# The first sparse attention layer takes its 32 tiles in a mixed order

## What was changed

The first sparse layer takes its tiles in the order `ORDER1`. By their slots the tiles are then 2, 2, 15, 2, 8, 8, 2, 7, 7, 1, 6, 6, 1, 6, then five of 5, six of 4 and seven of 3. Their places in the rings are computed anew from that order. Loads of index tables, masks and the stores of the rows use the tile's own number. The second attention layer keeps its order.

```diff
-PLACE1 = placed2([(c + 2) * ROW for c in CAPS], RING1, SPARE1)
+ORDER1 = [26, 27, 0, 28, 1, 2, 29, 3, 4, 30, 5, 6, 31] + list(range(7, 26))
+CAPS1 = [CAPS[o] for o in ORDER1]
+PLACE1 = placed2([(c + 2) * ROW for c in CAPS1], RING1, SPARE1)
...
             def block_of(t):
-                at, n = PLACE1[t][0], (CAPS[t] + 1) * ROW
+                at, n = PLACE1[t][0], (CAPS1[t] + 1) * ROW
...
-                        sp.dma_start(x2[t * P:(t + 1) * P, :], x2b[t % XB]).then_inc(S[X_OUT[t % XB]], 16)
+                        sp.dma_start(rows(x2, ORDER1[t]), x2b[t % XB]).then_inc(S[X_OUT[t % XB]], 16)
...
-                    gather(pool, ring_at(at + CAPS[t] * ROW, WHOLE), own1, tabw[:, t, 2 * SLOTS:2 * SLOTS + 1], N - 1, lane(S, "own_in", t), False)
-                    for k in range(CAPS[t]):
-                        gather(pool, block[:, k, :], rows1, tabw[:, t, k:k + 1], 2 * N - 1, lane(S, "kv_in", t), True)
+                    gather(pool, ring_at(at + CAPS1[t] * ROW, WHOLE), own1, tabw[:, ORDER1[t], 2 * SLOTS:2 * SLOTS + 1], N - 1, lane(S, "own_in", t), False)
+                    for k in range(CAPS1[t]):
+                        gather(pool, block[:, k, :], rows1, tabw[:, ORDER1[t], k:k + 1], 2 * N - 1, lane(S, "kv_in", t), True)
...
```

More of the change, by code:

```diff
@@ L1192, in sync @@
                         sp.wait_ge(S["x_ready"], t + 1)
-                        sp.dma_start(x2[t * P:(t + 1) * P, :], x2b[t % XB]).then_inc(S[X_OUT[t % XB]], 16)
+                        sp.dma_start(rows(x2, ORDER1[t]), x2b[t % XB]).then_inc(S[X_OUT[t % XB]], 16)
                     if t >= 2:
                         sp.wait_ge(S["q2_ready"], t - 1)
-                        sp.dma_start(q2[(t - 2) * P:(t - 1) * P, :], qo[(t - 2) % QB]).then_inc(S["q_out%d" % ((t - 2) % QB)], 16)
+                        sp.dma_start(rows(q2, ORDER1[t - 2]), qo[(t - 2) % QB]).then_inc(S["q_out%d" % ((t - 2) % QB)], 16)
                 for k in range(XB):
@@ L1224, in total @@
                     pe.matmul(bank, ident, x, start=True, stop=False)
-                    for k in range(CAPS[t] + 1):
-                        mm = pe.matmul(bank, ident, block[:, k, D:2 * D], start=False, stop=(k == CAPS[t]))
+                    for k in range(CAPS1[t] + 1):
+                        mm = pe.matmul(bank, ident, block[:, k, D:2 * D], start=False, stop=(k == CAPS1[t]))
                     mm.then_inc(S["summed"], 1)
@@ L1328, in product @@
                 def product(t):
-                    n = CAPS[t] + 1
+                    n = CAPS1[t] + 1
                     keys = block_of(t)[1][:, :, 0:D]
                     q = asked(t).rearrange("p (o n) -> p o n", o=1).to_broadcast([P, n, D])
-                    dve.wait_ge(lane(S, "kv_in", t), landed(t, lambda v: CAPS[v]))
+                    dve.wait_ge(lane(S, "kv_in", t), landed(t, lambda v: CAPS1[v]))
                     dve.wait_ge(S["queried"], t + 1)
@@ L1380, in body @@
                     front.wait()
-                    front(dve.tensor_tensor(lg3, lg3, negb[:, t, 0:n].rearrange("p (s o) -> p s o", o=1).to_broadcast([P, n, H]), ALU.add))
+                    front(dve.tensor_tensor(lg3, lg3, negb[:, ORDER1[t], 0:n].rearrange("p (s o) -> p s o", o=1).to_broadcast([P, n, H]), ALU.add))
                     if paired:
@@ L1389, in body @@
                     front(dve.tensor_tensor(pk3, lg3, l_max.rearrange("p (o h) -> p o h", o=1).to_broadcast([P, n, H]), ALU.is_equal))
-                    front(dve.scalar_tensor_tensor(out=tabw[:, t, 0:n - 1], in0=tabf[:, t, SLOTS + 1:SLOTS + n], scalar=-1.0e-24,
+                    front(dve.scalar_tensor_tensor(out=tabw[:, ORDER1[t], 0:n - 1], in0=tabf[:, ORDER1[t], SLOTS + 1:SLOTS + n], scalar=-1.0e-24,
                                              in1=block[:, 0:n - 1, 2 * D:2 * D + 1].rearrange("p s o -> p (s o)"),
```

## What the kernel has to compute

```python
Q, K, V = x @ WQ.T, x @ WK.T, x @ WV.T            # per head, 8 heads of 32
attn = einsum('hqd,hkd->hqk', Q, K) * SCALING + (Q @ we.T + be)
attn = softmax(attn + where(adj > 0, 0.0, -inf))
hard = (attn == max(attn, axis=-1)) / HEADS
out = einsum('hqk,hkd->hqd', hard, V)
x = layernorm(x + out)
```

## The kernel as it stood

| what | before |
|---|---|
| time, median of 3 runs | 1045.78 us (1044.35 to 1049.6) |
| the profiled execution's own time | 1049.03 us |
| its span | 1047.2 us |
| TensorE (matmul) busy | 801.8 us, 77% |
| VectorE busy | 692.3 us, 66% |
| GpSimd busy | 435.6 us, 42% |
| ScalarE busy | 338.7 us, 32% |
| first layer's gathers, first and last start | 431.5 and 661.4 us |
| second layer's first gather | 688.6 us |

### Profiler output for the unedited kernel

One profiled execution on the slowest core, in us unless ns is written; L12 is line 12 of the kernel. 1 busy time (PEld: TensorE's weight loads), 2 busy tenths in 40 slices (PEclk: granted clock), 3 DMA queues, 4 the chain that ended last, 5 costly groups with the idle time before them and its releaser, 6 DMA issues. The chain is left out here.

```text
span 1047.2 us, 14762 instructions
## 1 busy us (share of the span) xinstructions
PE 801.8 (77%) x4416; PEld 530.0 (51%) x4416; DVE 692.3 (66%) x2178; ACT 338.7 (32%) x938; POOL 435.6 (42%) x436
## 2 busy tenths in 40 slices
PE   6979999999999997227787889845666677643884
PEld 5735555555555453116665667624444445432763
DVE  4687778888888833367888899804654556741475
ACT  0513333234332343000112223324443444421375
POOL 1400000000000066777777777257777777730000
PEclk9989999999999998559899999967888988986987
DMA  8666787867873132556888989543479644415012
GB/s 282 68 71 114 120 136 119 135 129 126 128 128 87 62 114 90 152 168 197 243 267 270 279 296 299 171 144 115 120 140 178 162 133 151 137 50 183 1 66 95
DMA packets 77950, 155.15 MB, mean 148 GB/s; under 512 B 13041, under 2 KB 41715, under 8 KB 77872
## 3 DMA queue, kind: packets, MB, share of 16 engines
q0 software_dynamic: 31200, 95.35, 43.8%
q1 hardware_dynamic: 46672, 58.87, 16.3%
HBM read 184.28 MB, written 34.77 MB: 209 GB/s over the span
## 5 line engine op out<-in xcount | busy, mean ns | idle before, releaser
L495 PE MATMUL ps<-s_region,s_adj 128*128 128x512 f16 x1024 | 244.2, 382 | 0.0
L1136 POOL DMA_INDIRECT s_region<-x,s_region x143 | 150.2, 1050 | 69.4 <-issue 42.4
L495 PEld LDWEIGHTS ps<-s_region,s_adj 128*128 128x128 fp8e4 x1024 | 98.4, 98 | 115.3 <-issue 20.4
L1490 PE MATMUL ps<-s_region,s_cf 128*128 128x256 f32 x350 | 104.0, 457 | 63.5 <-ACT s_region L1522 63.5
L1136 POOL DMA_INDIRECT s_region<-rows,s_region x133 | 133.6, 1004 | 43.4 <-issue 40.3
L1548 DVE CUSTOM_DVE_ANT_0 ps<-s_region 128x256 f32<-128x256 f32 x175 | 69.0, 457 | 104.3 <-DMA s_region<-x,s_region 103.9
L293 POOL DMA_DIRECT2D s_adj<-in_adj_tiles x32 | 17.4, 543 | 263.2 <-PE ps L422 233.5
L1490 PEld LDWEIGHTS ps<-s_region,s_cf 128*128 128x128 f32 x350 | 75.9, 228 | 90.3 <-ACT s_region L1522 62.7
L1522 ACT ACTIVATE s_region<-s_region 128x256 f32<-128x256 f32 x175 | 73.3, 496 | 1.0
L1226 PE MATMUL ps<-s_region,s_cf 128*128 128x256 f32 x266 | 68.6, 412 | 0.0
L1334 DVE TENSOR_TENSOR s_region<-s_region,ps 128x1280 f32<-128x1280 f32 (+8 forms) x24 | 39.1, 1631 | 39.0 <-DMA s_region<-rows,s_region 36.8
(11 more groups left out here) (243 smaller groups left out, 1588.3 us busy)
## 6 DMA issues: line engine op xcount, KB each, us to landing
s_adj<-in_adj_tiles POOLq DMA_DIRECT2D x38, 512.0 KB, 8.7
rows<-s_region SPq DMA_DIRECT2D x32, 264.0 KB, 2.5
s_region<-in_xx SPq DMA_DIRECT2D x32, 256.0 KB, 5.5
rows<-s_region SPq DMA_DIRECT2D x32, 256.0 KB, 3.2
s_region<-yst SPq DMA_DIRECT2D x4, 1032.0 KB, 9.2
s_adj<-in_xT SPq DMA_DIRECT2D x4, 1024.0 KB, 9.2
x<-s_comb SPq DMA_DIRECT2D x32, 128.0 KB, 4.2
q<-s_weights SPq DMA_DIRECT2D x32, 128.0 KB, 4.5
```

What stands on the lines that cost most here:

```text
L495: mm = pe.matmul(BANK_A[a % 2], adj8[:, a, c, :], xp[:, c, :], start=(c == 0), stop=(c == T - 1))
L1136: pool.indirect_dma_start(out=out_ap, out_offset=None, in_=src, in_offset=bass.IndirectOffsetOnAxis(ap=idx, axis=0), bounds_check=last, oo ...
L1490: mm = pe.matmul(bank, ident, block[:, k, :], start=(k == 0), stop=(k == CAPS[t]))
```

## Timing with the edit

Run time went up by 1.7%.

With the mixed order the kernel took 1063.86 us (median of 4, 1061.9 to 1066.56) against 1046.64 us before (4 runs, 1044.35 to 1049.6): a ratio of 1.0172, with a 95% interval of 1.0142 to 1.0202. By these medians it is 17.2 us slower, and their quotient, 1.0165, lies inside the interval.

The account below looks back on a forecast made before the run. The prediction took GpSimd's gathers to pace the first layer. Plus 19 to 22 us of waits, minus 7 to 8 us at the end, was given as plus 12 us: 1058 us, range 1049 to 1066.

Parts of the forecast that it names:

- the mechanism: First sparse layer: the fifth tile takes rows 0 to 10 and waits for the largest tile's sum; GpSimd idles 21 to 22 us.
- The term of GpSimd's waits: First sparse layer: GpSimd's idling for ring rows, entered in the sum as plus 19 to 22 us.
- The long wait: At the fifth tile's gathers: GpSimd idles 21 to 22 us where it idled 2.5, until the largest tile is summed.
- The forecast sum: Largest tile summed about 54 us in: 22 gathers (29 us), 2 us landing, 14.5 us on VectorE, 9 us of sums.
- The waits at the eighth and ninth tiles: First sparse layer: GpSimd idles 1 to 3 us more at these tiles, which wait three places back.
- The gain at the end: First layer's tail: last tile picked about 7 us after the last gather instead of 15; 7 to 8 us gained.
- the rest of the end: First layer's tail after the last tile is picked: claimed to stay the same.
- VectorE's earlier start: Start of the first layer: VectorE starts some 17 us earlier, without shortening a stretch that GpSimd paces.
- The layers behind: After the first sparse layer: claimed unchanged.

## Looking back

### Why the prediction was right, and which terms were off

The prediction was 1058 us with a range of 1049 to 1066, slower. The measured time is 1063.9 us, 17 us above before where 12 were forecast. The direction and the mechanism held; the size of the loss was set too low.

**The main cause: GpSimd stops 23.2 us for the sum of the largest tile.** The prediction said that the 17-row block, taken third, lies at rows 8 to 25 of a 27-row ring, that the fifth tile finds room only over it, and that its gathers wait until the large tile is summed. The trace after has this wait with TensorE's sum as what ended it, 23.2 us, where the kernel before waits 2.5 us. With the order of the change kept and only the first five blocks placed so that the sixth tile instead of the fifth waits, the wait was 11.6 us and the kernel took 1046.45 us, level with before (ratio 1.0011, 0.9993 to 1.003). With the order of before kept and one block placed so that nine gathers fewer fit in ahead of the wait, it was 14.4 us and the kernel took 1059.05 us (ratio 1.0121). So the placement under the order, not the order by itself, carries nearly all of the loss; that the kernel with hand-placed blocks came out level is its remaining wait, 9.1 us more than before's, against a shorter end of the layer (6.1 us). The size follows from a subtraction: the time at which the largest tile is summed (54.7 us after the first gather) less that of the gathers which fit ahead of the first reuse of its rows (25 x 1.3 us), which gives 22.2 us, and 0.9 us more until the next gather starts.

**The term of GpSimd's waits was too small.** It was put at 19 to 22 us more than before; the gathers took 23.4 us more. The long wait was forecast at 21 to 22 us and measured 23.2. The forecast sum ended some 54 us after the first gather, and it ended at 54.7, but partly because two misses cancel: the largest tile's rows were there and its product began at 29.6 us, not at 31; VectorE took 14.7 us, about as forecast (14.5); and the summing took 10.3 us, not 9. The next gather then began 0.9 us after the sum, which the forecast had left out. The waits at the eighth and ninth tiles, put at 1 to 3 us together, were 1.4 and 2.3, 3.7 us together.

**The gain at the end was a little too large.** It was said that small tiles at the end leave VectorE behind, that tiles of four blocks run level with their gathers, and that the last tile would be masked 7 us after the last gather instead of 15, a gain of 7 to 8 us. Counted from the end of the last gather it was 8.8 us instead of 15.2, and the gain 6.4 us; the rest of the end took 12.0 us both times, as was said. VectorE's products after, the first two of these lines being two tiles of four blocks apart, show the level run: 10.5 us for two tiles, whose eight gathers take 10.4 us. In the kernel before, VectorE's lag was not all its own price per tile: in the last seven tiles it stood idle three times for TensorE's query matmuls, 2.9 us in all, and after, in its last seven tiles, once for 0.2 us.

```profile
662.02 1.22 DVE L1338 TENSOR_TENSOR s_region<-s_region,ps 128x1024 f32<-128x1024 f32 x1 [0.17 <-PE ps L1256]
...
672.48 1.22 DVE L1338 TENSOR_TENSOR s_region<-s_region,ps 128x1024 f32<-128x1024 f32 x1
...
687.31 1.22 DVE L1338 TENSOR_TENSOR s_adj<-s_adj,ps 128x1024 f32<-128x1024 f32 x1
```

That this gain belongs to the last tiles and not to GpSimd's stop was tested: with the old order and a stop of 14.4 us, 26.9 us passed from the last gather to the next layer, as before (27.2); with four-block tiles last it was 20.3 to 22.9 us in the four kernels that end so.

**VectorE's earlier start gave nothing.** The prediction said so, as GpSimd paces the stretch. VectorE's first product started at 436.8 instead of 453.4 us, 16.6 us sooner, or 14.0 us counted from each kernel's first gather. The gathers without GpSimd's waits took 226.4 us after and 227.4 before.

**The sum.** Plus 23.4 for the gathers and minus 6.4 for the tail is 17.0 us, against plus 19 to 22, minus 7 to 8. The first came out 1.4 us above its range and the second 0.6 us below, both of them on the side of a slower kernel, and the 12 us written down was also at the low end of its own terms, which give 11 to 15. The layers behind were called unchanged, and took 1.5 us less in the two profiled executions. Those two differ by 12.9 us as a whole and the medians by 17.2, so the close match of 17.0 with the medians is in part luck.

### What to carry to other kernels

Where blocks of unlike size share a ring, a new order is also a new placement: list which block waits for which, and compare the time at which the awaited block comes free with the work that fits ahead of it. The largest block holds its rows longest, so it needs as much issued work as possible between it and the first reuse; placing the first small tiles in the spare ring put 34 gathers ahead in place of 25, and the kernel took 1046.5 us in place of 1063.9. Small tiles can cost in the middle as at the end. With large and small tiles alternating there, they took 4.3 us off the end and brought a wait of 4.8 us: VectorE's work for a tile of two blocks was over before TensorE had summed the six-block tile ahead of it, and in the program VectorE's next step stood behind that sum. Two tiles of six and two blocks cost VectorE 10.3 us of work, about as much as two of four, but 2.2 to 3.9 us of waiting besides.

### What the runs showed of the hardware

TensorE's clock was lower around the stop. Windows of after, and then of before (length, then busy us and count of PE, PEld, DVE, ACT and POOL, the granted clock, DMA share, GB/s):

```profile
470.00:500.00 30.00, 16.85 (x50) 12.82 (x50) 9.19 (x18) 1.88 (x5) 12.00 (x12) 0.73 0.39 114
```

```profile
470.00:500.00 30.00, 22.70 (x91) 18.17 (x90) 23.82 (x32) 1.35 (x4) 21.45 (x22) 0.90 0.68 197
```

Over these 30 us the granted clock averaged 0.73 of full speed, where the kernel before had 0.90. TensorE had stood idle for 7.9 us until VectorE had masked the largest tile (to 473.3 us) and for 5.3 us until gathered rows had landed (to 488.9 us). The low clock did not begin with the stop, though: both kernels had 0.50 just before the largest tile's sum (462 to 473 us after, 458 to 468 us before). TensorE's timeline of after has a tile's four query matmuls behind the stop and, for another tile, 24 us later:

```profile
490.02 2.07 PE L1256 MATMUL ps<-s_weights 128*128 128x256 f32 x4 [0.47 <-ACT s_weights L1282]
...
513.86 1.03 PE L1256 MATMUL ps<-s_weights 128*128 128x256 f32 x4
```

They take 2.07 us and then 1.03 us, a factor of two, as between the clock's levels of 1.2 and 2.4 GHz; the granted clock was 0.52 from 490 to 496 us and 1.00 from 507 to 513. The clock bore on GpSimd's wait as well: the largest tile's 32 summing matmuls took 9.27 us after, at a granted clock of 0.74 from 473 to 484 us, and 8.30 us before, at 0.81 from 468 to 477. What it added to the kernel's time in all was not measured by itself; it is inside the 17 us.
